# Causal attention: the values' product with a stationary operand of 32 columns in place of 17, one pass over a step's queries in place of two

**Trace summary.** How to read it: one execution, slowest core, us unless ns; L and a number is a source line. 1 busy time by engine, 2 the same in 40 slices (tenths; PEclk the granted TensorE clock), 3 DMA queues, 4 the chain that set the end, 5 groups by cost and what they waited for, 6 DMA issues and landing times. The chain is left out here.

```text
span 2101.8 us, 38466 instructions
## 1 busy us (share of the span) xinstructions
PE 1801.4 (86%) x15460; PEld 1033.7 (49%) x15460; DVE 1180.7 (56%) x1855; ACT 899.6 (43%) x1765; POOL 141.4 (7%) x147
## 2 busy tenths in 40 slices
PE   6887638826999999999999999999979089999997
PEld 3554424514444455454545545455358056666665
DVE  4885679927767676777868677576036111221211
ACT  3553223311666565665757566465525011111111
POOL 1002202220000000000000000000000500000000
PEclk9999769965889797898989789598566589999999
DMA  3001103575017235050502205000061611111110
GB/s 99 3 2 41 42 27 122 184 161 65 19 69 146 75 43 140 4 67 7 67 7 39 32 4 67 6 7 4 3 204 53 241 35 39 37 31 39 31 39 19
DMA packets 75424, 121.88 MB, mean 58 GB/s; under 512 B 23761, under 2 KB 50257, under 8 KB 71154
## 3 DMA queue, kind: packets, MB, share of 16 engines
q1 hardware_dynamic: 68722, 104.14, 21.3%
q0 software_dynamic: 4368, 12.92, 1.6%
q10 hardware_dynamic: 2160, 2.37, 0.4%
HBM read 67.41 MB, written 52.06 MB: 57 GB/s over the span
## 5 line engine op out<-in xcount | busy, mean ns | idle before, releaser
L926 DVE TENSOR_REDUCE mxTB<-PS 128x2 f32<-128x1024 f32 (+3 forms) x640 | 675.2, 1065 | 299.8 <-PE PS L989 168.9
L903 ACT ACTIVATE PRTB<-PS 128x512 f32<-128x512 f32 (+3 forms) x1280 | 611.3, 532 | 393.4 <-PE PS L1030 191.8
L1057 PE MATMUL PS<-PRTB,V 128*17 128x256 f32 (+4 forms) x4864 | 413.4, 418 | 27.3 <-ACT OTTB L911 27.0
L1030 PE MATMUL PS<-stkTB 49*128 49x512 f32 (+3 forms) x1280 | 364.8, 532 | 9.1 <-DMA stkTB<-nmrTB 7.1
L989 PE MATMUL PS<-stkTB 48*128 48x512 f32 (+3 forms) x1280 | 303.1, 446 | 39.3 <-DMA stkTB<-ptB_dram 21.2
L1030 PEld LDWEIGHTS PS<-stkTB 49*128 49x128 f32 x1280 | 153.1, 210 | 295.9 <-ACT PRTB L903 216.0
L1454 PE MATMUL PS<-WV,xTD 128*128 x560 | 249.2, 599 | 0.9 <-DVE xTD L1406 0.9
L1424 DVE TENSOR_TENSOR uD<-sgD,PS 128x1024 f32<-128x1024 f32 x35 | 42.8, 1222 | 258.9 <-PE PS L1454 258.9
L989 PEld LDWEIGHTS PS<-stkTB 48*128 48x128 f32 x1280 | 152.4, 221 | 62.2 <-DVE mxTB L926 39.7
L1057 PEld LDWEIGHTS PS<-PRTB,V 128*17 128x17 f32 x4864 | 85.3, 99 | 170.0 <-issue 91.8
L1454 PEld LDWEIGHTS PS<-WV,xTD 128*128 128x128 f32 x560 | 105.0, 193 | 120.1 <-issue 120.0
(11 more groups left out here) (150 smaller groups left out, 1818.8 us busy)
## 6 DMA issues: line engine op xcount, KB each, us to landing
stkTB<-ptB_dram SPq DMA_DIRECT2D x96, 256.0 KB, 15.8
ptB_dram<-PBPB SPq DMA_DIRECT2D x8, 2048.0 KB, 6.9
xs_dram<-ZRTB SPq DMA_DIRECT2D x5, 1848.0 KB, 6.7
xsD<-xs_dram SPq DMA_DIRECT2D x35, 264.0 KB, 2.7
WV<-wv_dram SPq DMA_DIRECT2D x4, 2048.0 KB, 14.2
X<-x_dram SPq DMA_DIRECT2D x8, 512.0 KB, 9.2
x1d_dram<-X SPq DMA_DIRECT2D x8, 512.0 KB, 3.0
y0d_dram<-ADPB SPq DMA_DIRECT2D x2, 2048.0 KB, 13.4
```

The costliest lines, as they stand in the source:

```text
L903: act.activation(PR[:, n % NP, off:QC], pS[n % 3][:, off:QC], ACT.Exp).then_inc(e_done, 1)
L926: dve.reduce_max(mx[:, q % 2, 2 * p:2 * p + 2, i, k], pM[n % 2][:, :, 0:width(c, i, k)], AX.X).then_inc(m_got, 1)
L1030: last = pe.matmul(pS[n % 3][:, off:QC], stk[rows, g % NPAR, 1, e // 2, kt * P:(kt + 1) * P], stk[rows, g % NPAR, 0, e // 2, c * QC + off: ...
L1057: last = pe.matmul(pO[HD * j:HD * j + VW, cols], V[:, NT * b + kt, HG * hg + j, :], PR[:, (E * s + j) % NP, cols], start=r in BEGIN, stop= ...
```

**Starting point.**

- median of 3 runs: 2092.7 us (2086.47 to 2103.16)
- the profiled execution: 2103.8 us, span 2101.8 us
- granted TensorE clock, mean over the span: 0.842
- TensorE busy: 1801.4 us (86%)
- VectorE busy: 1180.7 us (56%)
- ScalarE busy: 899.6 us (43%)
- values' matmuls (line 1057): 4864 instructions, 413.4 us busy
- scores (line 1030): 1280 instructions, 364.8 us busy
- scores for the maxima (line 989): 1280 instructions, 303.1 us busy
- first score to last score of the causal attention: 518.9 to 1536.1 us

**Computes.**

```python
scores = jnp.einsum('bqhd,bkhd->bhqk', q, k) / jnp.sqrt(jnp.float32(D))
causal = jnp.tril(jnp.ones((T, T), dtype=bool))
scores = jnp.where(causal, scores, jnp.float32(-1e+30))
p = jax.nn.softmax(scores, axis=-1)
y = jnp.einsum('bhqk,bkhd->bqhd', p, v).reshape(B, T, C)
```

**Patch.** The values' stationary operand takes 32 columns from the first of a head's 17: the 15 behind them belong to the next head (or, at the very end, to a zeroed tail), and their products fall on rows of pO that nobody reads. pO is no longer cleared at the start. The values of a step are one product for each head over all its queries, which stands after both pairs of scores and before the second item; before, they were two products of half the queries each, except in the first step of a chunk.

```diff
@@ -877,7 +876,7 @@
 
         @block.gpsimd
         def _(pool):
-            pool.memset(ZB[:, :], 0.0).then_inc(zeroed, 1)
+            pool.memset(VV[:, N * H * VW:], 0.0).then_inc(zeroed, 1)
             pool.memset(ON[:, :], 1.0).then_inc(on_ready, 1)
             pool.memset(ZR[:, :], 0.0).then_inc(zr_ready, 1)
             pool.wait_ge(on_ready, 1)
@@ -890,7 +889,6 @@
 
         @block.scalar
         def _(act):
-            act.wait_ge(zeroed, 1)
             act.wait_ge(masks, 3)
             for s in range(NS * GG + PVLAG + 2):
                 for e in range(E):
@@ -1039,31 +1037,24 @@
                         rows = rows_of(e % 2, P // 2)
                         pe.matmul(pS[(E * s + e) % 3][:, off:off + P], HV[rows, 1, :], MK[rows, 1, :], start=False, stop=True).then_inc(s_done, 1)
 
-            def weigh(s, half):
+            def weigh(s):
                 g, r = divmod(s, NS)
                 b, hg = divmod(g, NG)
                 c, kt, off = STEPS[r]
-                if half == 0:
-                    pe.wait_ge(e_done, E * (s + 1))
-                    if r in BEGIN:
-                        pe.wait_ge(ot_ready, NC * g + CHUNKS.index(c))
-                w = (QC - off) // 2
-                cols = slice(off + half * w, off + (half + 1) * w)
+                pe.wait_ge(e_done, E * (s + 1))
                 if r in BEGIN:
-                    cols = slice(off, QC)
-                    if half:
-                        return
+                    pe.wait_ge(ot_ready, NC * g + CHUNKS.index(c))
+
                 for j in range(HG):
-                    last = pe.matmul(pO[HD * j:HD * j + VW, cols], V[:, NT * b + kt, HG * hg + j, :],
-                                     PR[:, (E * s + j) % NP, cols], start=r in BEGIN, stop=r in LAST and half == 1)
-                if half or r in BEGIN:
-                    last.then_inc(pv_done, 1)
+                    v = ((NT * b + kt) * H + HG * hg + j) * VW
+                    last = pe.matmul(pO[HD * j:HD * (j + 1), off:QC], VV[:, v:v + HD],
+                                     PR[:, (E * s + j) % NP, off:QC], start=r in BEGIN, stop=r in LAST)
+                last.then_inc(pv_done, 1)
 
             pe.wait_ge(consts, 80)
             pe.wait_ge(masks, 3)
             pe.wait_ge(zeroed, 1)
             pe.wait_ge(ones_put, 16 * 2 * NPAR)
-            pe.matmul(pO, ZB[:, 0:P], ZB[:, :], start=True, stop=True)
             for s in range(FIRST, END):
                 items = beside(s)
                 now = 0 <= s < NS * GG
@@ -1072,14 +1063,12 @@
                     score(s, (0, 1))
                 for t in items[:1]:
                     item(*t)
-                if late:
-                    weigh(s - PVLAG, 0)
                 if now:
                     score(s, (2, 3))
+                if late:
+                    weigh(s - PVLAG)
                 for t in items[1:2]:
                     item(*t)
-                if late:
-                    weigh(s - PVLAG, 1)
                 for t in items[2:]:
                     item(*t)
 
@@ -1544,14 +1533,15 @@
 
 
         y_rows = yB.rearrange("(b c i s) (g w) -> b g c s i w", b=B, c=NC, i=TC, g=NG)
-        with nc.sbuf_tensor("V", [P, N, H, VW], FP32) as V:
+        with nc.sbuf_tensor("VV", [P, N * H * VW + HD - VW], FP32) as VV:
+            V = VV[:, 0:N * H * VW].rearrange("p (n h w) -> p n h w", h=H, w=VW)
             with nc.sbuf_tensor("X", [P, N, C], FP32) as X:
                 local_phase(nc, PS, V, X, batch(x), wA, bAc, bAv, eo, identf, batch(x1d))
                 project_phase(nc, PS, V, X, wB, ln1w, ln1b, cw, ropec, ropes, identf, ptB, batch(y0d))
             WV = ctx.enter_context(nc.sbuf_tensor("WV", [P, E4 * CH * 2 * F], FP32, side="right"))
             step = CH * 2 * F
             early = [(WV[:, e * step:(e + 1) * step].rearrange("p (c n) -> p c n", c=CH), wv[e]) for e in range(E4)]
-            attend_causal(nc, PS, V, ptB, mqk, mkq, identf, identb, halves, lambda b, g, c: y_rows[b, g, c],
+            attend_causal(nc, PS, VV, ptB, mqk, mkq, identf, identb, halves, lambda b, g, c: y_rows[b, g, c],
                           early, xs.rearrange("(n p) c -> p n c", p=P))
         expert_layer(nc, PS, WV, yB, y0d, x1d, projw, rw, ln2w, ln2b, wp, rank, reset, lower, tiles, one, tok, slots, identf, xs, out, o_stored)
```

More of the change, by code:

```diff
@@ L713, in _, with attend_causal @@
                     transpose_parts(s - LP)
-def attend_causal(nc, PS, V, pt, mask_q, mask_k, identf, identb, halves, y_out, early, cleared):
+def attend_causal(nc, PS, VV, pt, mask_q, mask_k, identf, identb, halves, y_out, early, cleared):
     ctx = ExitStack()
@@ L780, in attend_causal @@
         MK = sb("MK", [P, 2, P], FP32R)
-        ZB = sb("ZB", [P, QC], BF16)
         ZR = sb("ZR", [P, XW], FP32)
```

**Outcome.** New time over old: 1.094, so slower.

| | before | after |
|---|---|---|
| median | 2097.9 us (4 runs) | 2291.2 us (4 runs) |
| range | 2086.5 to 2109.8 | 2266.0 to 2340.4 |
| ratio | | 1.094, 95% interval 1.088 to 1.100 |
| granted TensorE clock, mean over a run | 0.842 in the profiled execution | 0.747 to 0.787, median 0.773 |

The kernel became 193 us slower. Runs of one and the same kernel differ here along with their granted clock, so the clock stands beside the time wherever two kernels are compared, and a ratio with an interval is made from the runs within 1.5% of their kernel's fastest. The profiled execution of after took 2340.4 us at a clock of 0.747 and shows more half clock than the median run.

A forecast was written before the change was run, and what follows sets the result against it. TensorE's own order was taken to pace the causal attention; net of the saved head, 58 + 13 - 6 = 65 us of waits, some 15 less at half clock, gave +50 us: 2140 us, 1990 to 2215.

The forecast's parts named there:

- The wait itself: Causal attention: the fourth score waits for the step's first exponential, TensorE about 0.5 us; net +0.3 us a full step.
- The clock: Attention stretches at clock 0.50, some 360 us: up to half comes back, ending at 1980 us; held down longer, above 2200.
- the waits holding it down: TensorE's new waits in the attention could hold the clock down longer; the kernel then ends above 2200 us.
- More lit columns (128 in place of 68) raise the clock: Half-clock stretches of the attention: 128 lit columns might let the clock rise; with 165 us back, 1980 us.
- The wider operand costs nothing by itself: Values products: the wider stationary operand adds no time by itself, since as many columns stream.
- The saved head: Values products: undivided, 0.98 us a step in place of 1.12; 0.14 less, at most 40 us over 288 divided steps.

**Why the prediction was wrong.**

The main cause of the 193 us is the place of the values behind all four scores of a step. With the values put between the third and the fourth score instead, and all else as in the changed kernel, the time was 0.997 of before (0.992 to 1.002). The place makes the fourth score wait for the first exponential of the step, and the steps that take longer by it cost some 56 us at one and the same clock; the other 137 us or so go with a granted clock of 0.773 in place of 0.848. The place is needed for the loss, but it doesn't make all of it alone: with nothing but the order changed the kernel took 90 us more than before (2178.7 against 2088.2), with the undivided product of 17 columns too 144 more (2228.3 against 2084.1), and with 32 columns as well 183 more (2267.2 against 2084.1). How order, division and width act together on the clock stays open.

- **The wait itself: right in mechanism, near in size.** The prediction said that the fourth score must wait for the first exponential, because three score banks go round, and that all the values then stand behind the wait. The trace shows it: 2.84 us for a wide step at full clock in place of 2.42, and 4.50 in place of 4.28 at half clock, so 0.42 and 0.22 where the prediction put +0.3 on a full step and less at half clock. It put +50 us on the whole; with the order alone changed, a run at a clock of 0.860 took 56 us more than a run of before at 0.861, and the changed kernel itself took 2200.7 us at 0.819 where a run of before took 2152.3 at 0.816.
- **The clock: the step that failed.** The sum of +50 us kept the clock as it was, so a change of the clock stood in it at nothing. The prediction gave the clock's rise (more lit columns could raise it) a price of 165 us, and to the waits holding it down only a sentence, a time above 2200 us, outside the sum. It went down: the median is 0.773 in place of 0.848. Two runs of the changed kernel, 2200.7 us at 0.819 and 2292.3 at 0.772, put 19.5 us on each 0.01 of it; 0.848 to 0.773 is then 146 us, and the 193 us without the direct 56 leave 137. Windows of 140 us stand at 0.52 and 0.53 where before shows 0.81 to 0.93, and 28 us of wide steps with TensorE shown busy for 27.6 stand at 0.50.
- **Why the clock fell: open in part.** That the order has to do with it is shown: with the step's own values in the place of the wait, and nothing else changed, the clock's median was 0.861. That the wait by itself holds the clock down is not shown, and three things stand against it as the only cause. The order alone, with the same 2.84 us for a wide step, had a median clock of 0.831 (0.797 to 0.860). With 32 columns alone, in the old order without that wait, the clock stood at 0.50 from 1400 to 1660 us, with TensorE shown busy for 255 of the 260 us. And at half clock the changed kernel's trace shows next to no wait for the exponential, 0.2 us in all from 710 to 840 us. Added products of zeros in the place of the wait went with a clock of 0.81 in place of 0.78, but they are another sort of work, and the time didn't fall (2284.0 us). The Trainium skill, "TensorE: Matmul & The Clock Gate", A second HAM failure mode: psum-queue depth-cycling, tells of a kernel whose frequent short idle times between groups of matmuls make the clock oscillate. The runs here bear that out only in part: the order with the short waits had the lower clock, but it stood at half for some 140 us at a time, and a longer stretch came without those waits.
- **More lit columns (128 in place of 68) raise the clock: it did not come.** In the old order, 32 columns alone took 1.031 of before's time (1.016 to 1.046), with a median clock of 0.816 in place of 0.848. Where the wait was filled, 32 columns went with a clock of 0.861. How the width acts on the clock stays open; in no pair of kernels that differ by the width did the wider one have the higher clock.
- **The wider operand costs nothing by itself: nearly.** The eight loads took 0.16 us in place of 0.13, and a wide half step (a pair of scores, an item, half of the values) 1.24 in place of 1.21. At like clocks the kernel with 32 columns alone took 2136.2 us (0.828) where before took 2126.4 (0.829).
- **The saved head: right in size, wrong in what saves it.** The prediction took 0.14 us a step off for the undivided product, because each product of the values was read as having a head, a fixed time beside its columns. The head is paid when TensorE changes from scores to values: at full clock two halves in a row took 0.99 us where two apart took 1.12, and the undivided product 0.99 (at half clock 1.84 and 1.86), so that the order saved it, not the undivided product; at like clocks the kernels with and without the division in the changed order agree (2241.6 us at 0.797 and 2245.7 at 0.796).

**What to carry to other kernels.**

When an engine works in order, follow what each instruction waits for around one turn of the buffers, and put the longest block of work that is ready anyway into the time in which a result comes back from another engine; a saved head of 0.13 us is small beside a step that grew by 0.42 us. Where the granted clock stands at half for a part of the kernel, price a change of TensorE's order twice: once as its own time, and once as what the kernel would lose if the half clock lasted through the stretch (here 137 us beside 56). Don't take the lower clock as explained by the nearest wait until a kernel with the same wait shows it: here the order alone had a median clock of 0.831 and the whole change 0.773. Compare kernels at like clocks, run by run, before a difference of some per cent is given to a cause.

**What the runs showed of the hardware that was not expected.**

One kernel on one core ran at mean clocks from 0.747 to 0.819, and so from 2344.7 to 2200.7 us; before stayed between 0.816 and 0.867. TensorE can be shown busy for 255 of 260 us and hold a granted clock of 0.50 throughout, as with 32 columns alone. With added products of zeros in the place of a wait the mean clock was some 0.03 higher (0.81 beside 0.78). Two blocks of column-tiled products in a row pay their head of 0.13 us once.
